# Attention's second unit on its own table of steps, in a macaron block on eight cores

## The chip, the cores and the metric

The kernel runs as one program on the 8 cores of one Trainium2 chip. Each core computes 512 tokens of the output: a batch row of 1024 tokens is shared by two cores, and both compute keys and values for all 1024. The cores do not talk to each other. The metric is the device time of the slowest core, in microseconds. TensorE is called PE in the rows, VectorE DVE, ScalarE ACT, GpSimd POOL, and SyncE, which only issues transfers here, SP.

## The reference

A feed-forward block with routed experts, attention without a mask and with rotated queries and keys, and the feed-forward block again. What the change touches is the attention:

```python
qkv = x @ qkv_w + qkv_b                      # x: layer norm, (4, 1024, 128)
q, k, v = ...                                # 16 heads of 64
q, k = rot(q), rot(k)                        # r0 = t0*cos - t1*sin, r1 = t1*cos + t0*sin
attn = softmax(q @ k.T / sqrt(64))
out = (attn @ v) @ out_w + out_b
x = x + 0.5 * ffn(norm(x)); x = x + attention(norm(x)); x = x + 0.5 * ffn(norm(x))
```

## The kernel before

`attention_stage` works on 8 units of two heads (`UNITS`), each with 8 blocks of 128 keys (`KB`). One global counter g counts steps: in step g = 8U + kb the scores of block kb of unit U are computed, and each engine runs a loop over g from FIRST = -9 on. Which work an engine does in a step is looked up in tables of offsets, and within a step in the order in which the calls are written. The engines meet at semaphores only, and each works its queue strictly in order. Steps -9 to -1 and what stands ahead of them are called the prologue here.

**Items.** Queries and keys of a unit are three items: ("q", 0), ("k", 0), ("k", 1), since the keys fill two halves of 512 tokens. Every matrix product in float32r is done in two or three terms with a high and a low part. An item of units 1 to 7 goes through a chain: `project` on TensorE (three matmuls into the bank `proj`), `raw_rows` on ScalarE (copy with bias), `swap` on SP (four transfers that exchange rotation partners), `sin_term` on GpSimd, `cos_term` and `add_terms` on VectorE (in the bank `turned`), `high_part` on ScalarE, `low_part` on VectorE. The steps are `ITEM_AT` = [-16, -14, -11] relative to the unit's first step for `project`, and 1, 3, 4 and 5 steps after that for the rest. So unit 1's items are projected in steps -8, -6 and -3, unit 2's in 0, 2 and 5. Unit 0's items (`first_project`, `first_item`) don't use the transfers: their exchanged product is a second projection with exchanged weights. They sit in `item_ps` and `exchanged_ps`; item 2 shares the banks `turned` and `proj` with the ones before it.

**Maxima.** The softmax maximum of a unit is taken over eight score products (`max_scores` on TensorE into the two banks `max_ps`, `pair_max` on VectorE), one a step from step -9 + 8U on. Unit 0 uses `st` and `max_ps` in turn, later units `max_ps` alone, so each product waits for the reduction before it. `negate` (VectorE) closes them, `turn_max` transposes them on TensorE, `row` copies them on ScalarE, and the fourth term of `scores` subtracts them. Then ScalarE takes `exps`, and TensorE `values` one step later. VectorE and GpSimd sum the exps (`first_sum`, `later_sum`, `add`).

**Values.** V of all heads is projected in 16 groups of three matmuls (`project_values`, `values_out` copies them): four ahead of the loop and twelve by `V_AT` in steps -9 to -2. `value_bias` (TensorE) and `add_bias` (VectorE) add the bias once, by `BIAS_AT`.

VectorE's order within a step is: low part, cosine, add, bias, sums, back, normalise, maximum, negate.

Of the kernel before, what the change touches and what calls it, by code (L numbers as in the profile page):

```python
# [604 lines left out]
UNITS = HEADS // 2  # L605
KB = SEQ // P
QT = OWN // P
KH = SEQ // BANK
# [4 lines left out]
ITEMS = len(ITEM)  # L613

ITEM_AT = [-16, -14, -11]
RAW_AFTER, TERM_AFTER, ADD_AFTER, LOW_AFTER = 1, 3, 4, 5

# [13 lines left out]
V_GROUPS, V_BANKS = 2 * KB, 2  # L631
V_AT = {-9: 1, -8: 1, -7: 2, -6: 1, -5: 2, -4: 2, -3: 2, -2: 1}
V_BEFORE = V_GROUPS - sum(V_AT.values())
DIMS = HEADS * HD

OUT_FROM, EARLY_OUT = KB * (UNITS - 1), UNITS - 2
BIAS_AT = 1
EXCHANGED = UNITS
# [22 lines left out]
def attention_stage(nc, sem_of, name, x_sb, arena, early_in, ident, dram, rden_dram):  # L661

    with ExitStack() as ctx:
# [14 lines left out]
        v_ps = [o_ps[:], misc[:]]  # L678
        item_ps = [proj[:], turned[:], turned[:]]
        exchanged_ps = [st[:, 0, :], st[:, 1, :], proj[:]]  # L680

# [54 lines left out]
        def main_at(g):  # L736

            return divmod(g, KB) if 0 <= g < KB * UNITS else None

        def item_at(g):  # L740

            for j, at in enumerate(ITEM_AT):
                U, s = divmod(g - at, KB)
                if s == 0 and 1 <= U < UNITS:
                    return U, j
            return None

        def pair_at(g):

            U, n = divmod(g - PAIRS_FROM, PAIRS_MAX)  # L750
            return (U, n) if 0 <= U < UNITS else None

# [33 lines left out]
        def max_out(U, n):  # L786

            return st if U == 0 and n % 2 else max_ps

# [3 lines left out]
        def _(sp):  # L793
# [41 lines left out]
            for g in range(FIRST, LAST):  # L835
                if unit_at(g, LOAD_AT) is not None and unit_at(g, LOAD_AT) >= 2:
                    load(unit_at(g, LOAD_AT))
                if item_at(g - RAW_AFTER) is not None:
                    swap(*item_at(g - RAW_AFTER))
                if back_at(g, DEN_COPY_AT) is not None:  # L840
                    turn_den(back_at(g, DEN_COPY_AT))
                if back_at(g, STORE_AT) is not None:
                    store_back(back_at(g, STORE_AT))
                if back_at(g, SPREAD_AT) is not None:
                    spread_back(back_at(g, SPREAD_AT))

        @block.gpsimd
        def _(pool):
# [35 lines left out]
            for g in range(FIRST, LAST):  # L884
                if item_at(g - TERM_AFTER) is not None:
                    sin_term(*item_at(g - TERM_AFTER))
                for at in POOL_SUMS:
                    U = unit_at(g, at)
                    if U is not None and at in pool_sums(U):
                        add(U, list(pool_sums(U)).index(at), pool_sums(U)[at])  # L890
                if unit_at(g, SPLIT_LOW_AT) is not None and unit_at(g, SPLIT_LOW_AT) >= 2:
                    split_low(unit_at(g, SPLIT_LOW_AT))

        @block.scalar
        def _(act):
# [85 lines left out]
            for v in range(4, V_BEFORE):  # L981
                values_out(v)
            for g in range(FIRST, LAST):
                if g == FIRST + 2:
                    high_part(0, 2)
                if g == 0:
                    widen()
                if item_at(g - RAW_AFTER) is not None:
                    raw_rows(*item_at(g - RAW_AFTER))
                if back_at(g, DEN_COPY_AT) is not None:  # L990
                    den_copy(back_at(g, DEN_COPY_AT))
                if main_at(g) is not None:
                    exps(g)
                for v in v_at(g):
# [5 lines left out]
                if item_at(g - ADD_AFTER) is not None:  # L1000
                    high_part(*item_at(g - ADD_AFTER))
                if unit_at(g, SPLIT_HIGH_AT) is not None and unit_at(g, SPLIT_HIGH_AT) >= 2:
                    split_high(unit_at(g, SPLIT_HIGH_AT))

        @block.vector
        def _(dve):
# [110 lines left out]

            for j in range(2):
                first_item(j)
            for j in range(2):  # L1120
                low_part(0, j)
            for g in range(FIRST, LAST):
                if g == FIRST + 1:
                    first_item(2)
                if g == FIRST + 3:
                    low_part(0, 2)
                if item_at(g - LOW_AFTER) is not None:
                    low_part(*item_at(g - LOW_AFTER))
                if item_at(g - TERM_AFTER) is not None:
                    cos_term(*item_at(g - TERM_AFTER))  # L1130
                if item_at(g - ADD_AFTER) is not None:
                    add_terms(*item_at(g - ADD_AFTER))
# [24 lines left out]
        def _(pe):  # L1157
# [14 lines left out]
            def project(U, j):  # L1172
# [14 lines left out]
            def first_project(j):  # L1187
# [4 lines left out]
                if j == 2:  # L1192
                    pe.wait_ge(hi_done, 2)
                    pe.wait_ge(lo_done, 2)
                pe.wait_ge(xt_hi, half + 1)
# [32 lines left out]
            def max_scores(U, n):  # L1228
# [24 lines left out]

            def scores(g):
                U, kb = main_at(g)
                par, keys = U % 2, slice(kb * P, (kb + 1) * P)
                qh, ql = q_hi[U % Q_RING], q_lo[U % Q_RING]
                if g == 0:
                    pe.wait_ge(max_read, PAIRS_MAX)
                    pe.wait_ge(fixed, 5)  # L1260
                if kb == 0:
# [8 lines left out]
                for i in range(2):  # L1270
                    nc.tensor.matmul(st[:, i, :], k_hi[par][MINE[i], keys], ql[MINE[i], :], start=False, stop=False)
                if kb == 0:
                    pe.wait_ge(row_done, U + 1)
                for i in range(2):
# [40 lines left out]

            first_project(0)
            first_project(1)
            for v in range(V_BEFORE):
                project_values(v)
            for g in range(FIRST, LAST):  # L1320
                if main_at(g) is not None:
                    scores(g)
                if unit_at(g, TURN_AT) is not None:
                    turn_max(unit_at(g, TURN_AT))
                if pair_at(g) is not None:
                    max_scores(*pair_at(g))
# [8 lines left out]
                if item_at(g) is not None:  # L1335
                    project(*item_at(g))
# [102 lines left out]
```

## Time and profile before

| | us |
|---|---|
| median of 3 runs | 558.07 |
| lowest and highest of them | 513.93, 562.59 |
| the profiled execution | 513.26 |
| its span, slowest core | 511.5 |
| spans of the eight cores | 507.6 to 511.5 |
| attention stage in it, about | 171 to 415 |
| the loop's first exp, its ninth | 211.08, 238.55 |

The three times lie far apart since the cores of a die run at a lower TensorE clock in some executions, whatever the kernel; the profiled one is an undisturbed one. In the rows an instruction has its start, its duration, engine and line; in square brackets is the engine's idle time ahead of it and who ended it. Lines are those of the kernel before.

### The profile page before, as it was taken

How to read it: one execution, taken by the hardware profiler on the slowest of the kernel's cores; microseconds unless marked ns; L12 is line 12 of the kernel's file. 1: busy time of each engine (PE TensorE's matmuls, PEld its weight loads, DVE VectorE, ACT ScalarE, POOL GpSimd, SP SyncE). 2: the span in 40 equal slices, each digit the busy share in tenths (PEclk: the TensorE clock that was granted, in tenths of full speed). 3: DMA queues.
4: the chain of work that ended last, by engine and by line, in shares of the span. 5: the costliest groups of instructions: out<-in, count | busy, mean ns of one | idle time of the engine just before them, and what ended most of it. 6: DMA issues, size and time to landing. Idle time of an engine off the chain costs nothing. (4 is left out here: it accounts for less than half of the span.)

```text
span 511.5 us, 7108 instructions; the slowest of 8 cores (507.6 to 511.5 us)
## 1 busy us (share of the span) xinstructions
PE 466.8 (91%) x2200; PEld 299.6 (59%) x2200; DVE 363.7 (71%) x611; ACT 290.5 (57%) x473; POOL 259.8 (51%) x191
## 2 busy tenths in 40 slices
PE   1998999999999389899999999999999948999995
PEld 1875688888887255454444444444445426768883
DVE  4579887777777577778788878787951274488663
ACT  2785566666665445645565646555543327877772
POOL 1448666666664312156566666555461301366663
PEclk9998999999999789799999999999999976999999
DMA  5308367777556101111121303121100108295610
GB/s 156 83 22 208 93 153 176 173 164 172 136 129 181 27 1 41 47 26 37 37 64 30 73 21 73 27 58 33 32 18 6 21 18 236 57 290 149 149 42 21
DMA packets 30645, 44.51 MB, mean 87 GB/s; under 512 B 9168, under 2 KB 20560, under 8 KB 30480
## 3 DMA queue, kind: packets, MB, share of 16 engines
q1 hardware_dynamic: 30608, 44.06, 34.5%
q8 instruction: 18, 0.29, 0.3%
q14 instruction: 19, 0.16, 0.1%
HBM read 37.83 MB, written 0.68 MB: 75 GB/s over the span
## 5 line engine op out<-in xcount | busy, mean ns | idle before, releaser
L283 POOL TENSOR_TENSOR ffn_h_lo<-ffn_h,ffn_h_hi 128x512 fp32r<-128x512 f32 x62 | 80.6, 1300 | 59.5 <-ACT ffn_h_hi L344 59.5
L951 ACT ACTIVATE arena<-attn_st 128x1024 f32<-128x1024 f32 x64 | 65.6, 1025 | 60.0 <-PE attn_st L1275 58.5
L1074 DVE TENSOR_REDUCE attn_mx<-attn_max 128x2 f32<-128x1024 f32 x60 | 73.2, 1219 | 34.4 <-PE attn_max L1241 34.3
L511 PE MATMUL ffn_bank<-ffn_x_hi,ffn_w_hi 128*128 128x512 f32 x192 | 76.6, 399 | 0.0
L512 PE MATMUL ffn_bank<-ffn_x_hi,w_lo 128*128 128x512 f32 x192 | 76.3, 397 | 0.0
L513 PE MATMUL ffn_bank<-ffn_x_lo,ffn_w_hi 128*128 128x512 f32 x192 | 75.3, 392 | 0.0
L428 DVE TENSOR_TENSOR ffn_sgc<-ffn_bank,ffn_cw_wide 128x512 f32<-128x512 f32 x72 | 49.7, 691 | 31.8 <-ACT ffn_bank L370 30.2
L370 ACT ACTIVATE ffn_bank<-ffn_bank 128x512 f32<-128x512 f32 x72 | 41.9, 582 | 49.6 <-PE ffn_bank L513 49.3
L1285 PE MATMUL attn_o_ps<-arena,attn_vp 128*64 128x512 f32 x256 | 69.6, 622 | 0.1
L344 ACT ACTIVATE ffn_h_hi<-ffn_h 128x512 fp32r<-128x512 f32 x96 | 60.1, 626 | 16.8 <-DVE ffn_h L431 11.1
L869 POOL TENSOR_TENSOR arena<-arena 128x1024 f32<-128x1024 f32 x22 | 58.3, 2652 | 11.0 <-ACT arena L951 10.6
L431 DVE TENSOR_TENSOR ffn_h<-ffn_sgc,ffn_bank 128x512 f32<-128x512 f32 x80 | 55.0, 687 | 2.7
L511 PE MATMUL ffn_bank<-ffn_h_hi,ffn_w_hi 128*128 128x512 f32 x96 | 39.3, 409 | 4.5 <-POOL ffn_h_lo L283 3.5
L513 PEld LDWEIGHTS ffn_bank<-ffn_x_lo,ffn_w_hi 128*128 128x128 f32 x192 | 36.7, 191 | 8.7
L866 POOL TENSOR_TENSOR arena<-arena 128x1024 f32<-128x1024 f32 x8 | 19.1, 2384 | 44.5 <-PE attn_misc L1297 39.3
L511 PEld LDWEIGHTS ffn_bank<-ffn_x_hi,ffn_w_hi 128*128 128x128 f32 x192 | 36.3, 189 | 8.7 <-issue 0.4
L858 POOL TENSOR_TENSOR arena<-arena 128x512 f32<-128x512 f32 x21 | 30.7, 1464 | 20.0 <-DMA arena<-arena 19.9
L512 PEld LDWEIGHTS ffn_bank<-ffn_x_hi,w_lo 128*128 128x128 f32 x192 | 36.2, 189 | 7.8
L270 POOL TENSOR_TENSOR w_lo<-ffn_raw,ffn_w_hi 128x384 fp32r<-128x384 f32 x32 | 33.2, 1044 | 11.3 <-ACT ffn_w_hi L314 11.3
L512 PE MATMUL ffn_bank<-ffn_h_hi,w_lo 128*128 128x512 f32 x96 | 38.5, 401 | 0.0
L277 POOL TENSOR_TENSOR arena<-arena 128x512 f32<-128x512 f32 x19 | 25.7, 1369 | 24.8 <-ACT arena L358 13.7
L513 PE MATMUL ffn_bank<-ffn_h_lo,ffn_w_hi 128*128 128x512 f32 x96 | 38.0, 396 | 0.0
(225 smaller groups left out, 843.1 us busy)
## 6 DMA issues: line engine op xcount, KB each, us to landing
ffn_cw_wide<-routing SPq DMA_DIRECT2D x72, 256.0 KB, 4.4
ffn_raw<-in_w_pairs SPq DMA_DIRECT2D x64, 192.0 KB, 6.4
arena<-arena SPq DMA_DIRECT2D x84, 64.0 KB, 2.0
attn_rden<-softmax_sums SPq DMA_DIRECT2D x14, 128.0 KB, 3.2
arena<-in_rope SPq DMA_DIRECT2D x1, 1024.0 KB, 8.3
attn_w_raw<-in_w_kq SPq DMA_DIRECT2D x7, 128.0 KB, 2.4
x_sb<-in_x SPq DMA_DIRECT2D x2, 256.0 KB, 3.7
arena<-in_w_v SPq DMA_DIRECT2D x1, 512.0 KB, 9.0
```

The costliest lines, as they stand in the source:

```text
L283: nc.gpsimd.tensor_tensor(h_lo[:, i % H_RING, :], h[:, i % H_RING, :], h_hi[:, i % H_RING, :].bitcast(F32), ALU.subtract).then_inc(lo_done, 1)
L344: nc.scalar.activation(h_hi[:, i % H_RING, :], src, ACT.Copy).then_inc(hi_done, 1)
L370: nc.scalar.activation(dst, gate_ps[k % 2][:], ACT.Silu).then_inc(silu_done, 1)
L428: nc.vector.tensor_tensor(sgc[:, b, :], silu, factor, ALU.mult).then_inc(t_done, 1)
L431: nc.vector.tensor_tensor(h[:, i % H_RING, :], sgc[:, b, :], up_ps[b][:], ALU.mult).then_inc(h_done, 1)
L511: nc.tensor.matmul(out, hi, mov_hi, start=first, stop=False, **kw)
L512: nc.tensor.matmul(out, lo, mov_hi, start=False, stop=False, **kw)
L513: return nc.tensor.matmul(out, hi, mov_lo, start=False, stop=last, **kw)
L869: nc.gpsimd.tensor_tensor(acc_p[:], acc_p[:], slot(U, kb), ALU.add).then_inc(sum_pool, 1)
L951: nc.scalar.activation(p[:, g % RING, :, :], st[:], ACT.Exp, scale=HD ** -0.5).then_inc(exp_done, 1)
L1074: nc.vector.tensor_reduce(mx[:, qt, :, kh], max_out(U, n)[:], AX.X, ALU.max).then_inc(max_read, 1)
L1285: last = nc.tensor.matmul(o_ps[i * HD:(i + 1) * HD, :], vp[:, kb, at:at + HD], p[:, g % RING, i, :], start=(kb == 0), stop=(kb == KB - 1))
```

## The change

It touches the tables and the order of the attention stage; no arithmetic is changed.

1. The three first items stand in a row on TensorE and VectorE. The third one moves to the banks `max_ps`. Unit 0's maxima use `st` for even and `max_ps` for odd numbers. VectorE's low parts of the first items come behind the first and the third maximum, in the order 2, 0, 1, and the second maximum on TensorE waits for the first of them (its bank).
2. Unit 1 has its own table `SECOND` of all steps of its items; unit 2's items are projected in steps 1, 3, 5. Unit 1's maxima stand in steps 1 to 6 (two in steps 3 and 5), unit 2's in 8 to 14 (two in step 11).
3. On VectorE the first maximum of such a double step is ahead of the low part, cosine and add of the step; the last one stays behind them.
4. `scores` is cut in two: `scores_open` (first three terms) and `scores_close` (the term with the maxima). Step 0's scores are opened ahead of `turn_max(0)`.
5. Value groups stand earlier in the steps (`V_AT`), the bias product in step 0 instead of 1 and its widened operand (`widen`) in step -4 instead of 0.

```diff
+EARLY_ITEMS = {2: [1, 3, 5]}
+EARLY_PAIRS = {1: {1: 1, 2: 1, 3: 2, 4: 1, 5: 2, 6: 1}, 2: {8: 1, 9: 1, 10: 1, 11: 2, 12: 1, 13: 1, 14: 1}}
+SECOND = {"project": [-6, -3, 0], "raw": [-5, -2, 1], "term": [-2, -1, 2], "cos": [-1, 0, 2], "add": [-1, 0, 3],
+          "high": [-1, 0, 3], "low": [0, 1, 4]}
+WIDEN_AT = -4
-V_AT = {-9: 1, -8: 1, -7: 2, -6: 1, -5: 2, -4: 2, -3: 2, -2: 1}
+V_AT = {-9: 2, -8: 2, -7: 2, -6: 1, -5: 2, -4: 1, -3: 1, -2: 1}
-BIAS_AT = 1
+BIAS_AT = 0
...
-        item_ps = [proj[:], turned[:], turned[:]]
-        exchanged_ps = [st[:, 0, :], st[:, 1, :], proj[:]]
+        item_ps = [proj[:], turned[:], max_ps[:, 0, :]]
+        exchanged_ps = [st[:, 0, :], st[:, 1, :], max_ps[:, 1, :]]
...
-            return st if U == 0 and n % 2 else max_ps
+            return st if U == 0 and n % 2 == 0 else max_ps
...
+            high_part(0, 0)
             for v in range(2):
                 values_out(v)
-            high_part(0, 0)
-            for v in range(2, 4):
+            high_part(0, 1)
+            for v in range(2, V_BEFORE):
                 values_out(v)
-            high_part(0, 1)
...
+            high_part(0, 2)
...
-            for j in range(2):
+            for j in range(ITEMS):
                 first_item(j)
-            for j in range(2):
-                low_part(0, j)
             for g in range(FIRST, LAST):
-                if g == FIRST + 1:
-                    first_item(2)
-                if g == FIRST + 3:
-                    low_part(0, 2)
+                for pair in pairs_at(g)[:-1]:
+                    pair_max(*pair)
...
-                if pair_at(g) is not None:
-                    pair_max(*pair_at(g))
+                for pair in pairs_at(g)[-1:]:
+                    pair_max(*pair)
+                if g == FIRST:
+                    low_part(0, 2)
+                    low_part(0, 0)
+                if g == FIRST + 2:
+                    low_part(0, 1)
...
                 if U == 1 and j == 0:
-                    pe.wait_ge(add_done, ITEMS)
+                    pe.wait_ge(hi_done, ITEMS)
+                    pe.wait_ge(lo_done, ITEMS)
...
                 if at == 0:
-                    pe.wait_ge(xt_evac, KH)
+                    pe.wait_ge(first_sin, 2)
                 if at == 1:
-                    pe.wait_ge(first_sin, 2)
+                    pe.wait_ge(first_sin, ITEMS)
+                    pe.wait_ge(lo_done, 1)
...
-            first_project(0)
-            first_project(1)
+            for j in range(ITEMS):
+                first_project(j)
             for v in range(V_BEFORE):
                 project_values(v)
             for g in range(FIRST, LAST):
+                if main_at(g) is not None and g > 0:
+                    scores_open(g)
                 if main_at(g) is not None:
-                    scores(g)
+                    scores_close(g)
+                if g == TURN_AT:
+                    scores_open(0)
                 if unit_at(g, TURN_AT) is not None:
                     turn_max(unit_at(g, TURN_AT))
-                if pair_at(g) is not None:
-                    max_scores(*pair_at(g))
-                if g == FIRST:
-                    first_project(2)
+                for pair in pairs_at(g)[:1]:
+                    max_scores(*pair)
...
+                for pair in pairs_at(g)[1:]:
+                    max_scores(*pair)
```

## Rows read from the trace of the kernel before

**Rows 1.** Cores: span from first to last instruction, mean granted TensorE clock.
```profile
core 0: 510.3 us, clock 0.966
...
core 7: 511.5 us, clock 0.962
```

**Rows 2.** Stretch of the loop, core 7: busy us, PE, PEld, DVE, ACT, POOL; PEclk, DMA.
```profile
240.00:264.00 24.00, 23.74 (x133) 10.69 (x131) 18.68 (x22) 13.52 (x18) 14.72 (x9) 1.00 0.18 39
```

**Rows 3.** Waits of PE, core 7, 183 to 241 us: total, times, longest us.
```profile
PE attn_misc L1251 <- DVE attn_neg L1083: 2.0, 1, 2.0
PE attn_proj L1183 <- DVE attn_turned L1044: 1.3, 1, 1.3
PE attn_max L1241 <- ACT attn_k_hi L929: 1.2, 1, 1.2
PE attn_max L1241 <- DVE attn_mx L1074: 0.8, 1, 0.8
```

**Rows 4.** Stretches as in rows 2: core 0, then core 7 twice (PEclk is third from the end).
```profile
208.00:220.00 12.00, 11.76 (x64) 6.87 (x65) 10.35 (x12) 6.09 (x8) 3.21 (x3) 0.86 0.20 50
...
186.00:194.00 8.00, 5.28 (x23) 3.37 (x22) 6.11 (x8) 2.58 (x5) 0.00 (x0) 1.00 0.00 0
...
208.00:220.00 12.00, 11.24 (x55) 6.58 (x57) 8.62 (x11) 5.07 (x7) 3.40 (x3) 0.72 0.21 52
```

**Rows 5.** Timeline of PE, core 7, prologue: start us, us, what.
```profile
198.56 0.49 PE L1241 MATMUL attn_max<-attn_k_hi,attn_q_hi 64*128 64x512 f32 x2
198.99 0.51 PE L1216 MATMUL attn_misc<-attn_k_hi,attn_x_hi 128*128 128x512 f32 x1
...
199.79 0.39 PE L1216 MATMUL attn_o_ps<-attn_k_hi,attn_x_hi 128*128 128x512 f32 x1
```

**Rows 6.** Timeline of PE, core 7, steps 1 to 3 of the loop.
```profile
217.41 2.05 PE L1225 MATMUL attn_misc<-arena,attn_oc 128*128 128x128 f32 x16
...
221.77 0.50 PE L1183 MATMUL attn_proj<-attn_x_hi,attn_w_hi 128*128 128x512 f32 x1
...
222.66 0.50 PE L1267 MATMUL attn_st<-attn_q_hi,attn_k_hi 64*128 64x512 f32 x2
...
223.70 0.40 PE L1241 MATMUL attn_max<-attn_k_hi,attn_q_hi 64*128 64x512 f32 x2
224.02 1.08 PE L1285 MATMUL attn_o_ps<-arena,attn_vp 128*64 128x512 f32 x4
```

**Rows 7.** Timeline of DVE, core 7.
```profile
184.14 0.74 DVE L1038 SCALAR_TENSOR_TENSOR arena<-attn_st,attn_qk_bias,arena 128x512 f32<-128x512 f32 x1
...
185.65 0.70 DVE L1044 TENSOR_TENSOR attn_turned<-attn_turned,arena 128x512 f32<-128x512 f32 x1
...
207.22 1.21 DVE L1074 TENSOR_REDUCE attn_mx<-attn_st 128x2 f32<-128x1024 f32 x1
208.47 0.17 DVE L1083 TENSOR_REDUCE attn_neg<-attn_mx 128x8 f32<-128x16 f32 x1
...
228.65 2.88 DVE L1053 TENSOR_TENSOR attn_turned<-arena 128x512 f32<-128x512 f32 x1
```

**Rows 8.** Timeline of ACT, core 7.
```profile
187.00 0.60 ACT L944 ACTIVATE attn_vp<-attn_misc 128x512 f32<-128x512 f32 x1
...
211.08 1.02 ACT L951 ACTIVATE arena<-attn_st 128x1024 f32<-128x1024 f32 x1 [0.15 <-PE attn_st L1275]
...
238.55 1.02 ACT L951 ACTIVATE arena<-attn_st 128x1024 f32<-128x1024 f32 x1 [1.64 <-PE attn_st L1275]
```

**Rows 9.** Timeline of SP's queue, core 7.
```profile
196.31 0.58 SPq L812 DMA_DIRECT2D arena<-arena  x1
```

**Rows 10.** Timeline of POOL, core 7.
```profile
200.25 1.28 POOL L858 TENSOR_TENSOR arena<-arena 128x512 f32<-128x512 f32 x1 [1.87 <-DMA arena<-arena]
...
228.61 2.36 POOL L869 TENSOR_TENSOR arena<-arena 128x1024 f32<-128x1024 f32 x1
```

More of the change, by code:

```diff
@@ L738, in main_at, with item_for, pairs_at @@
             return divmod(g, KB) if 0 <= g < KB * UNITS else None
+        def item_for(stage, g, after=0):
+            return (1, SECOND[stage].index(g)) if g in SECOND[stage] else item_at(g - after)
         def item_at(g):
+            for U, ats in EARLY_ITEMS.items():
+                if g in ats:
+                    return U, ats.index(g)
             for j, at in enumerate(ITEM_AT):
                 U, s = divmod(g - at, KB)
-                if s == 0 and 1 <= U < UNITS:
+                if s == 0 and 2 < U < UNITS:
                     return U, j
             return None
-        def pair_at(g):
+        def pairs_at(g):
+            for U, counts in EARLY_PAIRS.items():
+                if g in counts:
+                    first = sum(n for at, n in counts.items() if at < g)
+                    return [(U, n) for n in range(first, first + counts[g])]
             U, n = divmod(g - PAIRS_FROM, PAIRS_MAX)
-            return (U, n) if 0 <= U < UNITS else None
+            return [(U, n)] if 0 <= U < UNITS and U not in EARLY_PAIRS else []
         def unit_at(g, at):
@@ L837, in _ @@
                     load(unit_at(g, LOAD_AT))
-                if item_at(g - RAW_AFTER) is not None:
-                    swap(*item_at(g - RAW_AFTER))
+                if item_for("raw", g, RAW_AFTER) is not None:
+                    swap(*item_for("raw", g, RAW_AFTER))
                 if back_at(g, DEN_COPY_AT) is not None:
@@ L884, in _ @@
             for g in range(FIRST, LAST):
-                if item_at(g - TERM_AFTER) is not None:
-                    sin_term(*item_at(g - TERM_AFTER))
+                if item_for("term", g, TERM_AFTER) is not None:
+                    sin_term(*item_for("term", g, TERM_AFTER))
                 for at in POOL_SUMS:
@@ L973, in widen @@
                 nc.scalar.activation(v_wide, v_bias[:].unsqueeze(2).broadcast_to([P, UNITS, P]), ACT.Copy).then_inc(wide_done, 1)
+            high_part(0, 0)
             for v in range(2):
                 values_out(v)
-            high_part(0, 0)
-            for v in range(2, 4):
+            high_part(0, 1)
+            for v in range(2, V_BEFORE):
                 values_out(v)
-            high_part(0, 1)
-            for v in range(4, V_BEFORE):
-                values_out(v)
+            high_part(0, 2)
             for g in range(FIRST, LAST):
[L984 to L989, printed above, removed]
+                if item_for("raw", g, RAW_AFTER) is not None:
+                    raw_rows(*item_for("raw", g, RAW_AFTER))
                 if back_at(g, DEN_COPY_AT) is not None:
@@ L993, in _ @@
                     exps(g)
+                if g == WIDEN_AT:
+                    widen()
                 for v in v_at(g):
@@ L999, in _ @@
                     out_copy(unit_at(g, KB))
-                if item_at(g - ADD_AFTER) is not None:
-                    high_part(*item_at(g - ADD_AFTER))
+                if item_for("high", g, ADD_AFTER) is not None:
+                    high_part(*item_for("high", g, ADD_AFTER))
                 if unit_at(g, SPLIT_HIGH_AT) is not None and unit_at(g, SPLIT_HIGH_AT) >= 2:
@@ L1116, in last_part @@
                 nc.vector.tensor_tensor(o_t[:, U, cols], oc[:, U % 2, cols], rden[:, cols], ALU.mult).then_inc(norm_done, 1)
-            for j in range(2):
+            for j in range(ITEMS):
                 first_item(j)
-            for j in range(2):
-                low_part(0, j)
             for g in range(FIRST, LAST):
-                if g == FIRST + 1:
-                    first_item(2)
-                if g == FIRST + 3:
-                    low_part(0, 2)
[L1127 to L1132, printed above, removed]
+                for pair in pairs_at(g)[:-1]:
+                    pair_max(*pair)
+                if item_for("low", g, LOW_AFTER) is not None:
+                    low_part(*item_for("low", g, LOW_AFTER))
+                if item_for("cos", g, TERM_AFTER) is not None:
+                    cos_term(*item_for("cos", g, TERM_AFTER))
+                if item_for("add", g, ADD_AFTER) is not None:
+                    add_terms(*item_for("add", g, ADD_AFTER))
                 if g == BIAS_AT + 1:
@@ L1192, in first_project @@
                 if j == 2:
[L1193 to L1194 removed]
+                    pe.wait_ge(xt_evac, KH)
                 pe.wait_ge(xt_hi, half + 1)
@@ L1252, in turn_max, with scores_open @@
                 last.then_inc(fin_done, 1)
-            def scores(g):
+            def scores_open(g):
                 U, kb = main_at(g)
@@ L1258, in scores @@
                 if g == 0:
-                    pe.wait_ge(max_read, PAIRS_MAX)
-                    pe.wait_ge(fixed, 5)
+                    pe.wait_ge(max_read, PAIRS_MAX - 1)
                 if kb == 0:
@@ L1271, in scores, with scores_close @@
                     nc.tensor.matmul(st[:, i, :], k_hi[par][MINE[i], keys], ql[MINE[i], :], start=False, stop=False)
+            def scores_close(g):
+                U, kb = main_at(g)
+                par = U % 2
                 if kb == 0:
+                    pe.wait_ge(fixed, 5)
                     pe.wait_ge(row_done, U + 1)
@@ L1334, in _ @@
                     denominators(back_at(g, DEN_AT))
-                if item_at(g) is not None:
-                    project(*item_at(g))
+                if item_for("project", g) is not None:
+                    project(*item_for("project", g))
                 for v in v_at(g):
                     project_values(v)
+                for pair in pairs_at(g)[1:]:
+                    max_scores(*pair)
                 if g == BIAS_AT:
```

## The prediction

> **What bounds the kernel now.** I read the cores first [rows 1]: core 7, with 511.5 us, sets the time, and core 0 is only 1.2 us behind it, so what a change brings is read on the core that ends last afterwards, which need not be the same one. Then I read the stretches: inside the attention loop TensorE is busy 23.74 of 24 us while VectorE has 18.68 and ScalarE 13.52 [rows 2]. From step 16 on the loop is paced by TensorE's instruction stream, and that stream is the same before and after. The attention stage can therefore only become shorter by what TensorE loses before that: waiting, and running at a lower clock. TensorE's waits between 183 and 241 us [rows 3] are 2.0 us (transposing the maxima, on `negate`), 1.3 us (the first projection of unit 1, on the third first item), 1.2 us (the first maximum, on the high part of the keys) and 0.8 us (one maximum, on the maximum before it): 5.3 us. After the 2.0 us wait, the longest on TensorE there, the granted clock falls: over 208 to 220 us it is 0.86 on core 0 and 0.72 on core 7 [rows 4]. In the stretch with the 1.2 and 1.3 us waits (186 to 194 us, TensorE busy for 5.28 of 8) it stood at 1.00 [rows 4]. The two levels are 1 and 0.5, so core 0 ran 12 x 0.14 x 2 = 3.4 us at 1.2 GHz and core 7 6.7 us, and each lost half of that: 1.7 and 3.4 us. The pool is 5.3 + 1.7 = 7.0 us on core 0 and 8.7 us on core 7.
>
> **The change, part by part.** Nothing is added or removed in arithmetic. So I walk TensorE's new order with the durations of the old one, on core 7, and list the waits it meets. The blocks of the walk: a maximum occupies TensorE 0.43 us in the prologue (198.56 to 198.99) and a value group behind it 0.80 us, a second one 0.70 [rows 5]; a projection 0.89, scores 1.04, a maximum in the loop 0.33, values 1.0 and the value bias 2.0 us [rows 6]. On VectorE a first item takes 186.35 - 184.14 = 2.2 us, a maximum 1.21, a rotation step 0.69 [rows 7]. On ScalarE a copy takes 0.6 us and an exp 1.02 [rows 8]. SP's first transfer for an item is issued right behind its raw copy; from that issue (196.31, the first of four at 0.58 us [rows 9]) to GpSimd's sine product (200.25 [rows 10]) pass 3.9 us, and the product takes 1.3.
>
> *All first items in a row.* The third item is computed in the two maximum banks, so TensorE needn't wait for the second one's evacuation. VectorE goes through the three items back to back and is done at 186.4 + 2.1 = 188.5. ScalarE's high part of item 1 stands behind two value copies, at 187.2 to 187.8, so the first maximum starts at 188.15, as before (188.13): this wait stays in small pieces, 0.15 us. The second maximum now uses the banks of item 3 and waits for its low part, which is behind the first maximum on VectorE: 188.8 + 1.2 + 0.7 = 190.6, while TensorE is out of value groups at 190.1: 0.6 us. What goes is the 1.3 us wait: the projection of unit 1 is two steps later, behind six value groups more.
>
> *Unit 1's own table.* Maxima 2 to 7 of unit 0 follow at TensorE's pace (2.02 us with two value groups, 1.23 with one, 0.9 for each of two projections): starts at 192.7, 194.7, 196.8, 198.9, 200.2, 202.2. VectorE has only one low part (0.7) between them in place of seven rotation pieces, so its last maximum ends at 204.1 and `negate` at 204.2, not 208.6 [rows 7]. TensorE puts the value group and the six opened score products in front, is at 204.25 then, and the 2.0 us wait is gone. The transposes (0.65) and the row copy (0.6) are then bare, as scores are already open: 0.7 us of waiting. The first exp starts at 206.2 instead of 211.08 [rows 8].
>
> *What has been pushed into the loop.* In steps 0 to 7 VectorE now has eight maxima in six steps, and all of unit 1's rotation except item 0. Item 1: raw copy done 203.5, sine product at 207.5 to 208.8, add to 209.5, high part 210.2. Behind that high part on ScalarE stands the exp of step 1, and the first maximum of unit 1 waits for it on TensorE. TensorE has close, projection 0.9, value bias 2.0 and scores 1.04 in front: 205.65 to 209.9; wait 0.35. The value bias, moved up one step, is the cover; without it the wait is 2.3. Then single maxima wait for VectorE's reduction of the one before: 0.15 (step 1 to 2), 0.55 (step 2, behind bias add 1.7 and first sum 1.2), 0.5 (step 4, after the double step 3), 0.5 (step 6, after the double step 5), 0.15 at the turn of step 7. SP's four issues for item 2 of unit 1 end as item 0 of unit 2 asks for them (213.3 and 213.4), so no queue forms; GpSimd has 2 to 3 us between products until step 4. Waits after: 0.15 + 0.6 + 0.7 + 0.35 + 0.15 + 0.55 + 0.5 + 0.5 + 0.15 = 3.7 us. *The maximum before the rotation* on VectorE in steps 3, 5 and 11 is what lets the second maximum of the step begin 0.7 us sooner; bounds 0 and 3 x 0.69 = 2.1 us, in the walk already.
>
> *Clock.* The longest wait in the walk is 0.7 us; in the trace waits of 1.3 and 1.2 us left the clock at 1.00 and behind the one of 2.0 it fell [rows 3, 4]. I take back the whole 1.7 or 3.4 us.
>
> *Contention.* In step 5 of the old order a rotation product with both operands in SBUF took 2.88 us at 228.65, while GpSimd's sum ran from 228.61 to 230.97 [rows 7, 10]; otherwise it takes about 0.69. In the walk the same product of item 1 of unit 2 starts at 227.9, GpSimd's sum at 228.1: either order is possible. Bounds 0 and 2.2 us. I take 0.8, which is what TensorE had to wait behind it in the old order [rows 3]. The Trainium skill, SBUF — State Buffer, Who interferes with whom, says that whichever of VectorE with two SBUF inputs and a reading GpSimd starts first holds the shared read path for its whole instruction; the trace agrees (2.88 ends as the sum has ended). By that rule the term would be 0 or 2.2, not 0.8.
>
> **Sum.** Core 7: 5.3 + 3.4 - 3.7 = 5.0, span 506.5. Core 0: 5.3 + 1.7 - 3.7 = 3.3, span 510.3 - 3.3 = 507.0. So core 0 becomes the last, and of the slowest core's time 511.5 - 507.0 = 4.5 us go, less 0.8 for contention: 3.7 us. The profiled execution took 513.26 us (span 511.5 and 1.8 around it): 513.3 - 3.7 = 509.6 us. The median shown, 558.07, is of runs in which most ran at a disturbed clock; the undisturbed one of the three took 513.93, and my forecast is for such runs. The forecast is 0.7%, below the 2% that a measurement of this kernel tells from no change.
>
> **Rivals.**
> - *The new waits lower the clock again.* For it: eight waits of up to 0.7 us lie in some 40 us, none long. Against it: 1.3 and 1.2 us didn't do it. Its price is what the fall cost before, 1.7 to 3.4 us: 511.3 to 513.0 us. The Trainium skill, TensorE: Matmul & The Clock Gate, A second HAM failure mode: psum-queue depth-cycling, tells of micro-idles between groups that made the clock oscillate; the trace so far doesn't bear it out, as the waits of 1.2 and 1.3 us left the clock at 1.00.
> - *The prologue's gain is given back in the loop* (the change doesn't do what it says): VectorE is late in steps 1 to 6 by more than the walk has, since it carries about two maxima more there. Twice my loop waits and the full 2.2 us of contention: 509.6 + 2.2 + 1.4 = 513.2 us. For it: VectorE has 18.7 of 24 us even in the steady loop [rows 2].
> - *The loop's waits are hidden*, as TensorE's order has slack that the walk puts down as late: 2.2 us of loop waits and the 0.8 go: 506.6 us.
> - *Slower than before:* the single maximum buffer. In a double step TensorE must wait until the first maximum is reduced (0.6 of drain and 1.21), with only 0.9 to 1.0 us of other work between. If none of it is covered, three double steps cost 3 x 1.8 = 5.4 us, and each late reduction also delays the next rotation, thus the exp behind the high part on ScalarE (1.0 a step over three steps). That is 8.4 in place of the 2.2 us of loop waits in the sum, against 4.5 + 2.2 = 6.7 us gained ahead of the loop: 513.3 + 1.7 = 515.0 us. It decides from loop waits above 6.7 us; against it stands the walk, where the second maximum of a double step has waited 0 to 0.1 us.
>
> **Chances and range.** The forecast 0.50 (508 to 511), clock 0.15, given back 0.12, hidden 0.15, slower than before 0.08. The low end goes to the hidden case less 0.3% of scatter, the high end to the given-back case: 505.5 to 513.5. Over 2% faster would be below 503.0, more than the whole pool on core 0 (510.3 - 7.0 = 503.3): 0.02. Over 2% slower is above 523.5, 10 us of new waits: 0.03. Within 2%: 0.95.
>
> **What shows it.** Right: `negate` 4 us and the first exp 5 us earlier; no granted clock below 1.0 from 190 us on; the 2.0 and 1.3 us waits gone from TensorE's list; some six waits of 0.2 to 0.7 us on the maxima instead; the ninth exp (238.55 on core 7 [rows 8]) 5 us earlier. Wrong: a wait over 1 us at unit 1's first maximum (item 1's transfers late), a rotation product over 2 us in steps 3 to 7, a lower clock in any core at the start of unit 0, or waits at the double step 11, which the walk has as free.

## The result

The changed kernel took 510.23 us (median of 4, 509.51 to 510.54). Set against the kernel before, its ratio is 0.993 with an interval of 0.9906 to 0.9953, so it is 0.7% faster: the interval lies below 1, and the difference below the 2% that the prediction names. The second measurement (e12 below) gave 0.9934, 0.9915 to 0.9954. The medians of the kernel before, 558.07 at first and 536.69 with one run more, hold executions at a disturbed clock and don't enter the ratio. The forecast of 509.6 us was 0.993 of the profiled 513.26.

The cores of the changed kernel, span and mean granted clock, answer [rows 1]:

```profile
core 0: 506.1 us, clock 0.979
...
core 4: 508.8 us, clock 0.972
...
core 7: 504.5 us, clock 0.974
```

Core 4 ends last, not core 0; core 7, the last one before, is now the first. TensorE's waits on core 4 from 183 to 265 us (total, times, longest), to be set beside [rows 3]:

```profile
PE attn_max L1256 <- DVE attn_mx L1087: 2.1, 5, 0.6
PE attn_st L1294 <- ACT attn_neg_row L973: 0.8, 1, 0.8
PE attn_max L1256 <- DVE attn_k_lo L1081: 0.4, 1, 0.4
PE attn_max L1256 <- ACT attn_k_hi L945: 0.2, 1, 0.2
```

The waits of 2.0, 1.3 and 1.2 us are gone. Up to 241 us, where [rows 3] end, six of 0.2 to 0.8 us stand in their place, 2.9 us in all; the last two of the eight, 0.4 and 0.2 us, lie in unit 1. Three stretches of core 4 (columns as in [rows 2]):

```profile
186.00:194.00 8.00, 7.49 (x30) 4.52 (x29) 6.52 (x9) 5.71 (x10) 0.00 (x0) 1.00 0.00 0
208.00:220.00 12.00, 11.66 (x69) 6.18 (x69) 8.99 (x12) 5.76 (x9) 4.31 (x4) 1.00 0.21 53
240.00:264.00 24.00, 23.40 (x125) 10.18 (x125) 20.05 (x21) 12.71 (x17) 14.46 (x8) 1.00 0.20 45
```

The granted clock over 208 to 220 us is 1.00 where it was 0.86 and 0.72 [rows 4], and in 186 to 194 us TensorE is busy 7.49 us instead of 5.28. But in unit 1 (240 to 264 us) it is busy 23.40 us instead of 23.74 [rows 2]: something is given back there. VectorE's and ScalarE's timelines of core 4 show the turn into the loop and the ninth exp:

```profile
204.53 0.17 DVE L1096 TENSOR_REDUCE attn_neg<-attn_mx 128x8 f32<-128x16 f32 x1
```

```profile
206.93 1.02 ACT L967 ACTIVATE arena<-attn_st 128x1024 f32<-128x1024 f32 x1 [0.19 <-PE attn_st L1294]
...
234.16 1.02 ACT L967 ACTIVATE arena<-attn_st 128x1024 f32<-128x1024 f32 x1 [0.91 <-PE attn_st L1294]
```

Core 4 begins attention 0.3 us later than core 7 did before (first item 182.35 against 182.01), so `negate` is 4.3 us earlier and the first exp 4.5.

The cores begin attention at different times (first item from 180.5 to 182.5 us), so I compare stretches, not times. The table has, for each kernel, the median over its eight cores of the time from one exp's start to another's on ScalarE; "item" is VectorE's first instruction on a first item, "low clock" the range over the cores of the time at 1.2 GHz between 183 and 245 us. Where a core was still at 1.2 GHz at 183 us, that is counted too: the 0.5 of the changed kernel and 2.1 of the 8.9 of e6 are such rests and not falls in this stretch. Unit 0 is the stretch from the first exp to the ninth, units 1 and 2 the next two. The twenty-fifth exp is the first of unit 3; from there to the last exp every kernel takes 119.3 us.

| kernel | item to 1st exp | 1st to 9th | 9th to 17th | 17th to 25th | low clock |
|---|---|---|---|---|---|
| before | 29.09 | 25.79 | 24.18 | 24.71 | 3.4 to 6.8 |
| changed | 24.14 | 26.99 | 25.52 | 24.22 | 0 (0.5 on one) |
| changed, again (e12) | 24.16 | 26.94 | 25.52 | 24.22 | 0 |
| e1, no double step 11 | 24.00 | 28.86 | 24.17 | 24.70 | 0 to 3.4 |
| e2, rotation first | 24.00 | 26.75 | 25.52 | 24.22 | 0 |
| e3, bias late | 24.42 | 28.65 | 25.52 | 24.22 | 0 to 6.8 |
| e4, scores whole | 23.92 | 26.72 | 25.53 | 24.22 | 0 |
| e5, before with its wait filled | 28.50 | 25.27 | 24.18 | 24.70 | 0 (0.5 on one) |
| e6, changed with a stall | 26.07 | 27.25 | 25.53 | 24.22 | 0 to 8.9 |
| e7, first items in a row only | 31.06 | 25.06 | 24.18 | 24.71 | 4.1 to 6.8 |
| e9, waits covered | 24.18 | 27.11 | 25.53 | 24.22 | 0 (0.4 on one) |
| e10, rotation in the gaps | 29.27 | 25.94 | 25.52 | 24.23 | 3.4 |
| e11, and maxima from step 0 | 29.30 | 27.85 | 25.52 | 24.22 | 3.4 to 7.1 |
| e13, e10 with an earlier low part | 25.82 | 25.75 | 25.52 | 24.23 | 0 to 3.4 |

On the median core the change brings 4.95 us up to the first exp, costs 1.20 in unit 0 and 1.34 in unit 1, and gets 0.49 back in unit 2: 2.9 us. Cores with 6.8 us of low clock before (4, 5 and 7) had 27.5 us in unit 0; for them it is 4.6.

### The profile page after: what moved, and what is told of

Its sections match the earlier page's. It is cut to its first block and busy times, and to the rows that moved or that the text cites. A ratio compares the mean times of both kernels' runs of the same rounds, so it can differ in the third digit from the quotient of the medians.

```text
span 508.8 us, 7116 instructions; the slowest of 8 cores (504.5 to 508.8 us)
## 1 busy us (share of the span) xinstructions
PE 462.7 (91%) x2200; PEld 297.1 (58%) x2200; DVE 363.0 (71%) x611; ACT 290.3 (57%) x473; POOL 261.4 (51%) x191
## 5 line engine op out<-in xcount | busy, mean ns | idle before, releaser
L1087 DVE TENSOR_REDUCE attn_mx<-attn_max 128x2 f32<-128x1024 f32 x60 | 73.1, 1219 | 31.1 <-PE attn_max L1256 30.9
L874 POOL TENSOR_TENSOR arena<-arena 128x512 f32<-128x512 f32 x21 | 31.9, 1518 | 28.0 <-DMA arena<-arena 28.0
L277 POOL TENSOR_TENSOR arena<-arena 128x512 f32<-128x512 f32 x19 | 25.7, 1372 | 24.8 <-DVE ffn_tmp L482 24.8
```

Source lines behind the costliest of these rows:

```text
L1087: nc.vector.tensor_reduce(mx[:, qt, :, kh], max_out(U, n)[:], AX.X, ALU.max).then_inc(max_read, 1)
```

## The experiments

Each diff is against the changed kernel unless said otherwise; so are the numbers.

**e1, the double step 11.**

```diff
-EARLY_PAIRS = {1: {...}, 2: {8: 1, 9: 1, 10: 1, 11: 2, 12: 1, 13: 1, 14: 1}}
+EARLY_PAIRS = {1: {...}}
```

> Base is the changed kernel; unit 2's maxima go back to one a step in steps 7 to 14, so the double step 11 is gone. In the changed kernel the medians over the cores are: first exp to ninth 26.99 us, ninth to seventeenth 25.52, seventeenth to twenty-fifth 24.22 (before: 25.79 with the low clock, 24.18, 24.71). My theory: the double step and the maxima pushed back by it cost 0.35 us of one maximum more in unit 1 and 0.9 us of waits; so the second stretch falls to 24.2 to 24.6, the first grows by 0.3 to 0.5 (a maximum more in step 7), the third may grow by 0.5 as in the kernel before; the sum of the three falls by 0.2 to 0.8 us. Rival: the waits come from VectorE's load in units 0 and 1 as a whole, not from the double step; then they only move and the sum of the three stretches stays within 0.2 us of 76.7.

Unit 1 fell by 1.35 us to 24.17, but unit 0 grew by 1.5 to 2.0 even on the six cores with at most 0.9 us of low clock (28.46 to 29.01), and unit 2 by 0.48. On those six cores the three stretches add up to 77.3 to 77.9 us against a median of 76.73: 0.6 to 1.2 us worse. The other two also lost the clock for 3.4 us. TensorE's timeline of core 4 shows where the time goes, and all eight cores have this wait:

```profile
231.83 0.50 PE L1256 MATMUL attn_max<-attn_k_hi,attn_q_hi 64*128 64x512 f32 x2 [1.32 <-ACT attn_k_hi L945]
```

Unit 2's first maximum, in step 7, waits 1.3 us for a high part that is made in that same step, since unit 2's items are now a step later. So the double step does cost unit 1 1.35 us, and it is still the cheaper place. Neither theory had that wait, and both sums of theirs missed.

**e2, VectorE's maximum ahead of the rotation, undone.**

```diff
-                for pair in pairs_at(g)[:-1]:
-                    pair_max(*pair)
...
-                for pair in pairs_at(g)[-1:]:
+                for pair in pairs_at(g):
                     pair_max(*pair)
```

> Base is the changed kernel; VectorE does all maxima of a step behind its low part, cosine and add, as in the kernel before (the third part of the change undone). My theory: in steps 3, 5 and 11 the second maximum on TensorE starts up to 0.7 us later, bounds 0 and 2.1 us in all; by the trace of the changed kernel the second maximum meets no wait in steps 3, 5 and 11 and the first one is reduced 0.7 us ahead, so I expect 1.0 to 2.0 us more from first to seventeenth exp (52.5 in the changed kernel). Rival: the rotation done first brings the high part on ScalarE forward and with it the exp, which pays for it: within 0.3 us.

52.27 us from first to seventeenth exp against 52.51: nothing lost, as the rival said. This third part of the change brings nothing that shows here.

**e3, the value bias back in step 1** (`BIAS_AT = 1`).

> Base is the changed kernel; the value bias product goes back from step 0 to step 1. My theory: it was the cover of the wait for unit 1's first maximum; TensorE then waits 1.9 to 2.3 us there (0.2 in the changed kernel) and the stretch from first to ninth exp grows by 1.5 to 2.1 us from 26.99, if the clock stays at 1.0. A wait of 2 us may also bring the lower clock back, which adds 1.7 to 3.4 us more. Rival: the product delays the exps of step 1 as much as it covers, so moving it changes nothing within 0.3 us.

On the four cores at full clock or nearly so unit 0 takes 27.87 us, 0.9 more than the changed kernel's 26.99. TensorE waits on core 1:

```profile
PE attn_max L1256 <- ACT attn_k_hi L945: 1.7, 1, 1.7
PE attn_max L1256 <- DVE attn_mx L1087: 0.9, 2, 0.5
```

So the product was the cover, but worth 0.9 and not 1.5 to 2.1. The waits behind the one of 1.7 us are 0.9 us here; in the changed kernel they are 0.9 (core 1) to 1.5 (core 4) up to 241 us, so they explain a part of what is missing, and the rest stays open. The wait brought the low clock back on four cores for 3.4 or 6.8 us, and there unit 0 takes 29.42 or 30.9 us. Core 0, the same stretch as before:

```profile
208.00:220.00 12.00, 11.40 (x51) 6.90 (x53) 6.41 (x8) 4.62 (x7) 3.42 (x3) 0.72 0.19 45
```

**e4, step 0's scores not opened early.**

```diff
-                if main_at(g) is not None and g > 0:
+                if main_at(g) is not None:
                     scores_open(g)
...
-                if g == TURN_AT:
-                    scores_open(0)
```

> Base is the changed kernel; step 0's scores are not opened ahead of the transposes but issued whole in step 0, where the kernel before had them. My theory: their three terms can be issued in the 0.8 us in which TensorE waits for the row copy, since they need only the item parts, and the transposes no longer stand behind them, so the first exp comes 0.2 us earlier to 0.2 us later. Rival: opening early shortened the way to the first exp by the 0.7 us that the three terms take, so it comes 0.7 us later or more.

23.92 against 24.14: the split of `scores` gains nothing. The three terms fit into the wait for the row copy.

**e5, the kernel before with its 2.0 us wait filled.** Against the kernel before:

```diff
+            def fill():
+                pe.wait_ge(max_read, PAIRS_MAX - 1)
+                for _ in range(8):
+                    nc.tensor.matmul(max_ps[:, 0, :], x_hi[:, 0:P], x_hi[:, 0:BANK], start=True, stop=True)
...
+                if g == TURN_AT:
+                    fill()
```

> Base is the kernel before; eight spare matmuls (1.9 us at full clock) into the free maximum bank are issued by TensorE in its 2.0 us wait ahead of the transposes of step -1. They compute nothing that is used. The wait for the maxima's end itself stays. My theory: the low clock came from that wait, so the granted clock stays at 1.0 over 208 to 220 us on all cores and the stretch from first to ninth exp falls from 25.8 (cores with 3.4 us of low clock) and 27.5 (6.8 us) to 23.9 to 24.3, with the first exp 0 to 0.3 us sooner after the first item. Rival: the clock falls there for what the eight cores did before, or by load and not by the wait; then the stretch stays at 25 us or more with the clock below 1.0.

The granted clock stays at 1.00 (core 0):

```profile
208.00:220.00 12.00, 11.62 (x71) 6.89 (x69) 11.09 (x12) 6.56 (x9) 3.30 (x3) 1.00 0.22 56
```

So the fall came from the wait. The size was missed: unit 0 takes 25.27 us and not 23.9 to 24.3, and the first exp comes 0.6 us sooner after the first item, not 0 to 0.3. The price of the low clock is read from first item to ninth exp, median 53.8 us here. The kernel before has 54.3 to 54.9 on the five cores with 3.4 us of low clock and 56.5 to 56.7 on the three with 6.8: 0.5 and 2.7 us, not the half of the low time. These prices are rough, as e5's own cores lie between 53.6 and 54.3 us and the spare matmuls can themselves add to that. Among the five cores the price goes with the moment of the fall: on cores 1, 2 and 3 it came 0.1 to 0.7 us behind the 2.0 us wait, and they have 54.3 us; on cores 0 and 6 it came 1.4 us behind, and they have 54.8 and 54.9. Behind that wait come the transposes and the row copy; that TensorE waits for others there anyway, and so loses little, would fit, but was not separated.

**e6, the changed kernel with a stall:** two spare reductions on VectorE ahead of unit 0's last maximum.

```diff
                 wait(dve, neg_done, U)
+                if U == 0 and n == PAIRS_MAX - 1:
+                    for k in range(2):
+                        nc.vector.tensor_reduce(den_col[:, :, k], max_out(U, n)[:], AX.X, ALU.max)
```

> Base is the changed kernel; VectorE does two spare reductions (2.3 us) ahead of the last maximum of unit 0, so negate comes 2.3 us later and TensorE waits about 2.3 us more ahead of the transposes of step -1. The spare results are not used. My theory: first exp 2.3 us later, and the clock falls to 0.5 for 3 to 7 us as in the kernel before, which adds 0.5 to 3.4 us to the stretch from first to ninth exp (26.99); TensorE has slack there, so less than half of the low time may be lost. Rival: the new order is dense enough around the wait that the clock stays: then only the 2.3 us.

The first exp is 1.9 us later, or 2.9 on the three cores with the longest low time (6.9 to 8.9 us). TensorE's wait ahead of the transposes is 2.0 us, as in the kernel before. The clock of six of the eight cores fell behind it to 0.5, for 3.4 or 6.8 us; two stayed at 1.0. Cores 2 and 6, where the wait ends at 203.85 and 204.80 us:

```profile
204.00:212.00 8.00, 7.22 (x39) 5.53 (x38) 5.72 (x9) 4.15 (x6) 1.27 (x1) 0.79 0.21 47
...
204.00:212.00 8.00, 6.42 (x40) 4.41 (x41) 6.40 (x11) 4.72 (x7) 1.27 (x1) 1.00 0.17 43
```

The two cores at 1.0 take 25.6 and 26.0 us for unit 0: a 2 us delay in front gives 1.0 to 1.4 back. Of that, 0.6 shows in core 0's waits: none for item 1's high part (0.2 in the changed kernel), and 0.9 instead of 1.3 on maxima. With 3.4 us of low clock unit 0 takes 27.2. This is a price with no spare matmul in it, among cores of one execution: from first item to ninth exp 53.3 us with 3.4 us of low clock and 54.7 to 55.1 with 6.8, against 51.7 and 52.0 without, so 1.3 to 1.7 and 2.7 to 3.4 us. On the cores with 3.4 us the fall came 2.2 to 2.7 us behind the wait, later than in the kernel before.

**e7, first items in a row, with the old tables.**

```diff
-EARLY_ITEMS = {2: [1, 3, 5]}
-EARLY_PAIRS = {1: {...}, 2: {...}}
-SECOND = {"project": [-6, -3, 0], "raw": [-5, -2, 1], ...}
+EARLY_ITEMS, EARLY_PAIRS = {}, {}
+SECOND = {"project": [-8, -6, -3], "raw": [-7, -5, -2], ...}
...
-                if g == FIRST + 2:
+                if g == FIRST + 1:
                     low_part(0, 1)
```

> Base is the changed kernel; unit 1 and unit 2 get back the old table of steps and maxima (projections in -8, -6, -3 and 0, 2, 5, one maximum a step) and the value groups their old steps; the first items stay in a row, the scores of step 0 opened early. The low part of the third low item is one step earlier than in the changed kernel, as unit 1's first projection needs it. My theory: VectorE has seven rotation pieces (4.8 us) more ahead of negate, so the first exp comes 2 to 4.5 us later than in the changed kernel (24.14 after the first item; before 29.09), with a wait ahead of the transposes over 1 us and so a low clock on some or all cores. Rival: the row of first items is what gained; then the first exp comes within 1 us of 24.14.

The first exp comes after 31.06 us, 7 later than in the changed kernel and 2 later than before. TensorE's waits, core 0:

```profile
PE attn_proj L1198 <- DVE attn_k_lo L1081: 2.0, 1, 2.0
PE attn_max L1256 <- DVE attn_mx L1087: 1.3, 2, 0.8
PE attn_max L1256 <- DVE attn_k_lo L1081: 1.1, 1, 1.1
PE attn_misc L1266 <- DVE attn_neg L1096: 1.0, 1, 1.0
```

Unit 1's first projection, back in step -8, waits for the low part of the third low item, which stands behind two maxima on VectorE. The clock fell in or behind that wait, which itself comes behind the one of 1.1 us, on all eight cores, and on two of them (0 and 1) a second time, 3.1 us behind the wait of 1.0 us, after which TensorE had also waited 0.3 and 0.5 us. The row of first items with the old tables is a loss, and with the new table a gain; the table without the row was not run.

**e9, TensorE's waits covered.**

```diff
-SECOND = {"project": [-6, -3, 0], ...
+SECOND = {"project": [-6, -3, -1], ...
-V_AT = {-9: 2, ..., -5: 2, ...}
+V_AT = {-9: 3, ..., -5: 1, ...}
```

> Base is the changed kernel with two moves: unit 1's third projection goes from step 0 to the end of step -1, into TensorE's 0.8 us wait for the row copy, and one value group goes from step -5 to step -9, into the 0.4 us wait ahead of the second maximum. My theory: TensorE's waits of 0.8 and 0.4 us are filled, the first exp is 0.2 us earlier to 0.1 later, and the sum from the first item to the seventeenth exp (76.65) falls by 0.8 to 1.2 us. Rival: in units 0 and 1 it is VectorE's chain and the wait for item 1 of unit 1 that pace the steps; then TensorE only waits longer at unit 1's first maximum and the sum falls by less than 0.3.

From the first item to the seventeenth exp the median is 76.66 us against 76.62 (the 76.65 above adds up the medians of the stretches): nothing. TensorE's waits, core 4:

```profile
PE attn_max L1256 <- DVE attn_mx L1087: 1.4, 3, 0.5
PE attn_max L1256 <- ACT attn_k_hi L945: 0.9, 1, 0.9
```

The waits of 0.8 and 0.4 us are filled, and the one for unit 1's first maximum grew from 0.2 to 0.9. TensorE was ahead of item 1's chain through SP, GpSimd and VectorE there, as the rival had it.

**e10, e11 and e13: item 0's rotation into VectorE's gaps.** e10 changes the table alone. e11 also puts unit 1's maxima in steps 0, 1, 2, 3, 4 (two), 5, 6, the first behind the bias product. e13 is e10 with `low_part(0, 1)` at `FIRST + 1`.

```diff
-SECOND = {"project": [-6, -3, 0], "raw": [-5, -2, 1], "term": [-2, -1, 2], "cos": [-1, 0, 2], ...
+SECOND = {"project": [-7, -4, -1], "raw": [-6, -3, 0], "term": [-4, -1, 1], "cos": [-4, -1, 1], ...
```

> Base is the changed kernel; only the table SECOND differs: projections in steps -7, -4, -1, raw -6, -3, 0, sine -4, -1, 1, cosine -4, -1, 1, add and high -3, 0, 2, low -2, 1, 3. In the changed kernel VectorE stands idle for 0.8 us three times between steps -6 and -2 while TensorE makes the next maximum, and is what TensorE waits for in the loop. My theory: what paces steps 0 to 6 is VectorE's load and the late item 1 together; with item 0's rotation in those gaps and item 1 a step earlier, negate comes 0 to 0.7 us later, and the stretch from first item to ninth exp (51.1 in the changed kernel, cores 50.6 to 51.8) falls by 0.5 to 1.5 us. Rival: the single maximum bank, filled and reduced in turn, paces those steps; then less than 0.3 us is gained, as with the covered waits in the run before.

> As the run before, and unit 1's maxima begin in step 0 behind the value bias, with one double step (4) instead of two. My theory if the bank paces: a maximum moved into the 2 us behind the bias product takes one turn of the bank (0.6 of drain, 1.2 of reduction) off steps 1 to 6, and the stretch from first item to ninth exp falls by 1 to 2 us against the changed kernel (51.1), to 49.1 to 50.1. If VectorE's load paces, only what the run before brings. In time: 0.1 to 0.4% below the changed kernel.

> As e10_gaps, and VectorE's low part of first item 1 is done behind the second maximum (step -8) instead of the third (step -7), so that unit 1's first projection in step -7 needn't wait for it. In e10_gaps TensorE waited 2.0 us there, the clock fell for 3.4 us and the first exp came 29.3 us after the first item, against 24.2 in the changed kernel. My theory: that one wait, and the low clock and the late maxima behind it, are the 5 us: without it the first exp comes at 24.0 to 25.2 at a clock of 1.0, and item 0's rotation in VectorE's gaps then takes 0.5 to 1.0 us off the stretch to the ninth exp (26.9), so first item to ninth exp is 50.0 to 51.1. Rival: the gaps can't take the rotation since each piece of it comes when a maximum is due; then the first exp stays at 26 us or more and nothing is gained.

In e10 the one step earlier puts the first projection ahead of the low part that it waits for. TensorE, core 0:

```profile
195.06 0.48 PE L1198 MATMUL attn_proj<-attn_x_hi,attn_w_hi 128*128 128x512 f32 x1 [2.01 <-DVE attn_k_lo L1081]
```

The clock falls on all cores for 3.4 us and the first exp comes after 29.27 us: the prologue's gain is gone. e11 has the same wait and ratio 1.0061 (1.0039 to 1.0084), which is slower than before. Its earlier maxima brought a new wait of 1.6 us in step 2, on the reduction of the maximum before, and behind it the clock fell a second time on four cores; unit 0 takes 27.85 us and not less than in e10. e13 takes the 2.0 us wait away: 25.82 us, and unit 0 at 25.75, 1.2 less than in the changed kernel. From first item to ninth exp the median is 51.9 against 51.1 (the theory said 50.0 to 51.1), and the ratio is 0.995 (0.993 to 0.997), which can't be told from the changed kernel's. On two of its cores (3 and 6) the clock fell for 3.4 us behind a wait of 1.0 us for `negate`, and their first exp comes after 27.04 us. Both theories hold in part: the single wait was 3.5 of the 5.1 us, and the gaps take the rotation only at the price of 1.7 us in the prologue. No version that I ran is shown to beat the changed kernel: e4 and e2 took 509.57 and 509.95 us in one run each, against 509.51 to 510.54.

**e12, the changed kernel again.**

> The changed kernel itself, on the same chip as the two runs before, to set them beside it: 0.993 of the kernel before, 0.990 to 0.996; stretches as in its first profile within 0.5 us (24.1 to the first exp, 27.0 to the ninth, 25.5, 24.2), with a different core ending last, since the ends of the cores scatter by 2 us behind the last exp of attention.

As expected; core 0 ends last this time, 507.8 us.

## Why the prediction was right or wrong

- *The prologue* was right in size. Forecast: first exp 4.9 us earlier, measured 4.95. The second maximum's wait for the low part was sized at 0.6 us and measured 0.4; the row copy's at 0.7 and measured 0.8.
- *Which part of it gains* was only half right. "What goes is the 1.3 us wait" was put down to the row of first items; e7 shows that the row with the old table makes that wait 2.0 us. Row and table together gain; what the table gains without the row is open. e4 shows that opening the scores early, which the walk used, is not needed.
- *The loop's waits in unit 0* were nearly right: 1.7 us are listed on core 4 against the walk's 2.2 (0.2, 0.5, 0.6 and 0.4; the first maximum of unit 1 waits 0.2, walk: 0.35). The ninth exp, forecast 5 us earlier, comes 3.8 us earlier after the first item (medians 54.9 and 51.1), and 5.4 where 6.8 us of low clock went. The cover by the value bias is confirmed by e3, but at 0.9 us, not 2.
- *The double step 11, "which the walk has as free",* is the step that failed: unit 1 takes 25.52 us instead of 24.18, and e1, without that step, has 24.17. Of the 1.34 us, 0.33 are one maximum more, moved here from step 7 and no loss to the whole; 1.0 was missed. Unit 2 gives 0.49 back, where the kernel before waited once for a maximum (0.3 us on core 7, at 262.94). The walk had 0.5 us of waiting behind each of the double steps 3 and 5 (measured 0.5 and 0.4) but ended at step 7 and had none behind step 11. TensorE waits in steps 12 and 14, on all eight cores:

```profile
247.74 0.50 PE L1256 MATMUL attn_max<-attn_k_hi,attn_q_hi 64*128 64x512 f32 x2 [0.39 <-DVE attn_mx L1087]
...
253.84 0.50 PE L1256 MATMUL attn_max<-attn_k_hi,attn_q_hi 64*128 64x512 f32 x2 [0.20 <-DVE attn_mx L1087]
```

  Step 12's maximum waits since the second one of step 11 was made only at 245.92, at the end of that step, and is reduced until 247.68. Step 14's waits since the reduction in front of it stood behind a product with both operands in SBUF that took 2.42 us:

```profile
250.24 2.42 DVE L1066 TENSOR_TENSOR attn_turned<-arena 128x512 f32<-128x512 f32 x1
```

  The idle times listed are 0.6 of the 1.0 us. From start to start the two take more: the last term of the scores starts 0.79 and 0.60 us ahead of these maxima, against 0.23 where nothing waits, 0.9 us more in all.

- *The maximum before the rotation* was credited with up to 2.1 us; e2 measured none.
- *The clock.* That it would stay at 1.0 was right, and that the 2.0 us wait had brought it down is shown by e5 and, the other way round, by e6. "I take back the whole 1.7 or 3.4 us" was mis-sized: 0.5 and 2.7 by e5's comparison (1.0 to 1.1 on cores 0 and 6). "Each lost half of that" is near in other places: in e3 3.4 us cost 1.55 (29.42 - 27.87), in e6 1.3 to 1.7. "1.3 and 1.2 us didn't do it" holds for those waits on all cores of the kernel before and of e5, but isn't a limit: in e13 the clock fell on two cores behind a wait of 1.0 us, in e7 on two behind waits of 1.0, 0.3 and 0.5 us.
- *Contention* at 0.8 us in unit 0: on core 4 the product in question started at 229.23, 0.08 us ahead of GpSimd's sum, and took 0.70 us; the sum took 2.85 instead of 2.36. So this term was 0, one of the two values that the prediction names behind its 0.8. Another product took 1.46 us at 221.77; the 0.6 us wait behind it (224.41) is in the 2.9 us of new waits. What came near the bound was the product in unit 1, above.
- *"So core 0 becomes the last"* was wrong. Spans by core are no property of the core: first items scatter by some 2 us and the work behind the last exp took 103.5 to 105.6 us over the cores of the two kernels' profiles. Core by core subtraction was unsound; medians of stretches are what the change moves.

The sum came out near because the errors had different signs. For a core with 3.4 us of low clock before, the forecast was 5.3 + 1.7 - 3.7 - 0.8 = 2.5 us. The clock was worth 1.2 less, TensorE's new waits up to the ninth exp were 2.9 us on core 4 and not 3.7, contention added nothing to them (0.8), unit 1 cost 1.0 more and unit 2 gave 0.5: 5.3 + 0.5 - 2.9 - 1.0 + 0.5 = 2.4 us, against 2.9 in the medians; the roughness of the clock's price covers the 0.5. That the forecast of 3.7 us met the measured 3.6 is therefore luck in part. For a core with 6.8 us, 5.0 - 0.8 - 0.7 + 0.8 + 0.8 - 1.0 + 0.5 = 4.6 us, as measured. The ratio of 0.993 is 3.6 us of 514, between the two. Of the rivals, "given back in the loop" holds for 2.05 of the 4.95 us (1.20 + 1.34 - 0.49). The rival that the new waits lower the clock did not come true in the changed kernel, but e13, e1 and e3 show how near it is: waits of 1.0, 1.3 and 1.7 us were enough on some cores, and the longest of the changed kernel is 0.8.

## What to carry to other kernels

Where engines meet at in-order queues, a part of a change has no price of its own: the row of first items loses 2 us with the old table and belongs to a gain of 5 with the new one, and one projection a step too early (e10) costs more than the whole change brings, 4.1 against 2.9 us up to the twenty-fifth exp. Before filling a wait, ask what is late behind it: e9 filled two and moved them to the next late chain. Compare stretches between marks that every core has, over all cores, and not spans.

## What the runs showed of the hardware

- The same wait of TensorE does not do the same to the clock on every core of one execution. 2.0 us lowered it on all eight cores in the kernel before, e7 (with 1.1 us ahead of it), e10 and e11, but on six of eight in e6; 1.7 us (e3) on four, 1.6 us in step 2 (e11) on four, 1.3 us in step 7 (e1) on two. Behind 1.0 us ahead of the transposes it fell on two of eight in e13, on two in e7 (with 0.3 and 0.5 us more behind it), and on none in e10 and e11; 1.2 and 1.3 us in the prologue did it on none of the sixteen cores of the kernel before and e5. So the length of one wait alone doesn't decide it. In e3 it makes 27.87 against 30.9 us in unit 0.
- The price of the low clock differs for the same 3.4 us: 0.5 to 1.1 us in the kernel before (against e5), 1.55 in e3, 1.3 to 1.7 in e6. Within the kernel before it was lowest on the cores where the clock fell soonest behind the wait ahead of the transposes.
- VectorE's products with both operands in SBUF took 0.7 to 2.9 us depending on GpSimd's sums beside them: the same product 2.88 us where it started 0.04 us behind the sum (kernel before, core 7, 228.65), and 0.70 where it started 0.08 us ahead of it (changed kernel, core 4, 229.23), where the sum took 2.85 us instead of 2.36.
